# Batches overlapped, half of the probability tiles turned by VectorE and carried over DRAM, reciprocals broadcast by DMA

## The edit

The first projections, v and scores of the next batch are placed in the last two pairs of the batch before, within a layer. Of the 8 tiles of a pair, TensorE turns four (positions 2, 3, 6, 7, through one PSUM bank, copied by ScalarE alone). The other four are transposed by VectorE in blocks of 32x32, and the blocks are put in place by writing them to DRAM and reading them back, 1 MB each way for a pair. q and k are no longer stacked and doubled: a score tile is three products over 64 partitions, and the two heads of a pair use the two halves of the partitions in turn. Reciprocals are turned by VectorE, written to DRAM and read back as a broadcast, all from the same queue (SyncE's).

```diff
+        N_SC = 4
+        NB = NT // 2
         x_hi = sb("x_hi", [P, S], F32R)
         x_lo = sb("x_lo", [P, S], F32R)
-        q_st = sb("q_st", [P, 2, 2, S], F32R)
+        q_hi = sb("q_hi", [P, 2, S], F32R)
+        q_lo = sb("q_lo", [P, 2, S], F32R)
         k_sum = sb("k_sum", [P, S])
-        k_hi = sb("k_hi", [P, 2, 2, S], F32R)
-        k_lo = sb("k_lo", [P, 2, 2, S], F32R)
-        v_tok = sb("v_tok", [P, T, HP // 2 * P])
+        k_hi = sb("k_hi", [P, 2, S], F32R)
+        k_lo = sb("k_lo", [P, 2, S], F32R)
...
-        prob_t = sb("prob_t", [P, 2, 2, T, S])
+        prob_t = sb("prob_t", [P, 3, T, 2, P])
+        blocks = sb("blocks", [P, 2, 4, T, 2, 2, Q])
+        moved = sb("moved", [P, 4, T, 2, 2, Q])
...
+        rec_out = nc.dram_tensor("rec_out", (2, 2 * T, 4, Q), F32, kind="Internal").ap()
+        crossing = nc.dram_tensor("crossing", (2, 4, P, 4 * P), F32, kind="Internal").ap()
...
+        psS = (psS0, psS1, psS2, psS3)
...
+        v_first = (psS2, psS3, psT, psB)
+        v_bank = (psA, psB, psA, psA, psA, psB, psA, psB)
+        v_at = {(0, 6): 4, (2, 2): 5, (2, 4): 6, (5, 2): 7}
+        v_next = {(6, 6): 0, (7, 2): 1, (7, 4): 2, (7, 6): 3}
+        ff_bank = (psB, psA, psA, psB)
+        ff1_at = {(3, 2): 0, (3, 4): 1, (3, 6): 2, (4, 2): 3}
+        MOVES, TURNS = (0, 1, 4, 5), (2, 3, 6, 7)
...
+                def move_blocks(w):
+                    sp.wait_ge(s_blk, blk_count)
+                    for b in range(4):
+                        sp.dma_start(crossing[w % 2, b],
+                                     blocks[:, w % 2, b].rearrange("p c h t i -> p (c h t i)"))\
+                          .then_inc(s_sent[b], 16)
+                    sp.reg_add(blk_count, blk_count, 4)
+                    sp.wait_ge(s_pv, pv_count)
+                    for b in range(4):
+                        sp.wait_ge(s_sent[b], sent_count)
+                        sp.dma_start(moved[b * Q:(b + 1) * Q].rearrange("p a c h t i -> p a (c h t i)"),
+                                     crossing[w % 2, b].rearrange("(a j) x -> j a x", a=4))\
+                          .then_inc(s_mov[b], 16)
+                    sp.reg_add(pv_count, pv_count, 1)
+                    sp.reg_add(sent_count, sent_count, 16)
+                def spread_rec(w):
+                    sp.wait_ge(s_rect, rect_count)
+                    for a in range(4):
+                        sp.dma_start(rec_out[w % 2, :, a, :], rec_t[a * Q:a * Q + 2 * T, :]).then_inc(s_rsent, 16)
+                    sp.reg_add(rect_count, rect_count, 1)
+                    sp.wait_ge(s_rsent, rsent_count)
+                    for h, r in enumerate(halves):
+                        sp.dma_start(rec_row[r, :].rearrange("p (t q) -> p t q", t=T),
+                                     rec_out[w % 2].rearrange("(t h) a i -> h t (a i)", h=2)[h].unsqueeze(0)
+                                     .to_broadcast([DH, T, P])).then_inc(s_rrow, 16)
+                    sp.reg_add(rsent_count, rsent_count, 64)
...
+                    pool.wait_ge(s_khi, it * HP + p + 1)
+                    pool.tensor_tensor(k_lo[:, p % 2, :], k_sum[:], k_hi[:, p % 2, :].bitcast(F32),
+                                       ALU.subtract).then_inc(s_klo, 1)
...
-                def widen():
-                    rec_turns.wait()
-                    r_turns.wait()
-                    pool.tensor_copy(rec_wide[:], rec[:].rearrange("p (a t) -> p t a", t=T).unsqueeze(3)
-                                     .to_broadcast([P, T, 2, DH])).then_inc(s_wide, 1)
...
-                def k_double(it, p):
-                    for a, r in enumerate(halves):
-                        act.wait_ge(s_khi, (it * HP + p) * 2 + a + 1)
-                        act.activation(k_hi[halves[1 - a], p % 2, a, :], k_hi[r, p % 2, a, :].bitcast(F32),
-                                       ACT.Copy).then_inc(s_kdup, 1)
+                    act.activation(q_hi[:, p % 2, :], psA[:], ACT.Identity, bias=u_col[:, p % HP:p % HP + 1])\
...
-                def r_out(it, w):
-                    act.wait_ge(s_r, it * HP + w + 1)
-                    act.wait_ge(s_attn, it * HP + w + 1)
-                    act.activation(rec_row[:], psB[:], ACT.Copy).then_inc(s_rc, 1)
...
-                def copy_even(it, j):
-                    w, a, t = j // 8, j % 8 // T, j % T
-                    act.wait_ge(s_T, it * NT + j + 1)
-                    act.activation(prob_t[:, w % 2, a, :, t * P:(t + 1) * P],
-                                   psT[0].rearrange("p (c q) -> p c q", c=T), ACT.Copy).then_inc(s_ca, 1)
+                def copy_turned(it, j):
+                    w, s = j // 8, j % 8
+                    act.wait_ge(s_T, it * NB + w * 4 + TURNS.index(s) + 2)
+                    act.activation(prob_t[:, 2 if s >= 4 else w % 2, :, s % 2, :],
+                                   psT.rearrange("p (c q) -> p c q", c=T), ACT.Copy).then_inc(s_ca, 1)
...
+                def turn_blocks(it, j):
+                    w, t, h = j // 8, j % 8 // 4, j % 2
+                    if j % 8 == 0:
+                        dve.wait_ge(s_pv, it * HP + w + 1)
+                    dve.wait_ge(s_exp, it * NT + j + 1)
+                    dve.transpose(blocks[:, w % 2, :, :, h, t, :].rearrange("p b c i -> p c b i"),
+                                  prob[:, j % N_PROB, :].rearrange("p (c b i) -> p c b i", c=T, b=4))\
+                        .then_inc(s_blk, 1)
...
+                def turn_rec(it, p):
+                    dve.wait_ge(s_rec, it * HP + p + 1)
+                    dve.transpose(rec_t[:], rec_and[:]).then_inc(s_rect, 1)
...
+                        if s in MOVES:
+                            turn_blocks(it, j)
+                        if j + AHEAD < NT or more:
+                            least(it, j + AHEAD)
+                        if s == 1 and (w + 1 < HP or more):
+                            k_high(it, w + 1)
+                        if s == 2 and (w + 1 < HP or more):
+                            q_low(it, w + 1)
...
                 def scores(it, j):
-                    w, a, t = j // 8, j % 8 // T, j % T
-                    if j % T == 0:
-                        pe.wait_ge(s_qlo, (it * HP + w) * 2 + a + 1)
-                        pe.wait_ge(s_kdup, (it * HP + w) * 2 + a + 1)
-                        pe.wait_ge(s_klo, (it * HP + w) * 4 + 2 * a + 2)
-                    if j >= 3:
+                    w, t = j // 8, j % 8 // 2
+                    if t == 0:
+                        pe.wait_ge(s_qlo, it * HP + w + 1)
+                        pe.wait_ge(s_klo, it * HP + w + 1)
+                    if j >= N_SC:
                         pe.wait_ge(s_max, it * NT + j - 2)
-                    q = q_st[:, w % 2, a, t * P:(t + 1) * P]
-                    pe.matmul(psS[j % 3][:], q, k_hi[:, w % 2, a, :], start=True, stop=False)
-                    pe.matmul(psS[j % 3][:], q, k_lo[:, w % 2, a, :], start=False, stop=True)\
-                        .then_inc(s_S, 1)
+                    q = slice(t * P, (t + 1) * P)
+                    for i, (left, right) in enumerate(((q_hi, k_hi), (q_hi, k_lo), (q_lo, k_hi))):
+                        for a, r in enumerate(halves):
+                            mm = pe.matmul(psS[(j + a) % N_SC][:], left[r, w % 2, q], right[r, w % 2, :],
+                                           start=(i == 0), stop=(i == 2))
+                            if i == 2:
+                                mm.then_inc(s_S, 1)
                 def transposes(it, j):
+                    n_turn = it * NB + j // 8 * 4 + TURNS.index(j % 8)
                     pe.wait_ge(s_exp, it * NT + j + 1)
-                    if j >= 2:
-                        pe.wait_ge((s_ca, s_cv)[j % 2], it * (NT // 2) + j // 2 + 1)
+                    pe.wait_ge(s_ca, n_turn + 1)
                     for n in range(T):
-                        mm = pe.transpose(psT[j % 2][:, n * P:(n + 1) * P],
+                        mm = pe.transpose(psT[:, n * P:(n + 1) * P],
                                           prob[:, j % N_PROB, n * P:(n + 1) * P], ident[:])
                     mm.then_inc(s_T, 1)
-                def prob_v(it, w, n):
+                def prob_v(it, w):
                     p = (w - 1) % HP
-                    if n == 0:
-                        pe.wait_ge(s_ca, it * (NT // 2) + 4 * w + 1)
-                        pe.wait_ge(s_cv, it * (NT // 2) + 4 * w + 1)
-                        if w == 1:
-                            pe.wait_ge(s_y1, it + 1)
-                        else:
-                            pe.wait_ge(s_attn, it * HP + w + 1)
-                    for a, r in enumerate(halves):
-                        c = slice(p % 4 * P + a * DH, p % 4 * P + (a + 1) * DH)
-                        mm = pe.matmul(psV[r, :], v_tok[:, n, c], prob_t[:, p % 2, a, n, :],
-                                       start=(n == 0), stop=(n == T - 1))
-                    if n == T - 1:
-                        mm.then_inc(s_pv, 1)
```

(192 more changed lines are left out.)

401 lines of the change are left out of this document (174 added, 227 removed).

## The program it belongs to

```python
for i in range(4):                                   # layers; x is (4, 512, 128)
    q, k, val = split(h @ W_qkv[i])                  # 16 heads of 64
    kr = r @ W_r[i]
    AC = einsum('bqhd,bkhd->bhqk', q + u, k)
    BD = einsum('bqhd,khd->bhqk', q + v, kr)
    prob = softmax((AC + BD) / 8, axis=-1)
    vec = einsum('bhqk,bkhd->bqhd', prob, val)
    h = layer_norm(h + vec @ W_o[i], ...)
    h = layer_norm(relu(h @ W_ff1[i] + b_ff1[i]) @ W_ff2[i] + b_ff2[i], ...)
# afterwards: adaptive layer norm and the mixture of experts (not touched)
```

## Baseline

| quantity | value |
|---|---|
| median of three runs | 2535.68 us |
| profiled execution, its time / its span | 2527.1 us / 2525.2 us |
| mean granted TensorE clock | 0.975 |
| TensorE (PE) busy | 2377.4 us, 94% |
| weight loads (PEld) busy | 1641.1 us, 65% |
| VectorE (DVE) busy | 1752.0 us, 69% |
| ScalarE (ACT) busy | 1773.4 us, 70% |
| GpSimd (POOL) busy | 930.2 us, 37% |
| DMA | 27.44 MB, mean 11 GB/s |

### Its profile

One profiled execution on the slowest core, in us unless ns is written; L12 is line 12 of the kernel. 1 busy time (PEld: TensorE's weight loads), 2 busy tenths in 40 slices (PEclk: granted clock), 3 DMA queues, 4 the chain that ended last, 5 costly groups with the idle time before them and its releaser, 6 DMA issues. The chain is left out here.

```text
span 2525.2 us, 45701 instructions
## 1 busy us (share of the span) xinstructions
PE 2377.4 (94%) x13516; PEld 1641.1 (65%) x13516; DVE 1752.0 (69%) x4418; ACT 1773.4 (70%) x3701; POOL 930.2 (37%) x806
## 2 busy tenths in 40 slices
PE   7999999998999999999999999989989999987998
PEld 3667666665666666665666666656666666656997
DVE  6768777676767676777767677767767776775124
ACT  5768777786867686877868686768768686844452
POOL 5434343433434344434334343425333443422000
PEclk8999999999999999999999999999999999998999
DMA  2000000001000000000000000000000000030000
GB/s 79 14 12 1 2 1 1 2 9 35 5 12 1 2 1 2 1 35 10 10 8 1 2 1 2 1 35 9 10 8 1 2 1 2 1 93 2 1 0 18
DMA packets 36409, 27.44 MB, mean 11 GB/s; under 512 B 10744, under 2 KB 32640, under 8 KB 35584
## 3 DMA queue, kind: packets, MB, share of 16 engines
q1 hardware_dynamic: 36096, 23.64, 3.4%
HBM read 22.59 MB, written 1.05 MB: 9 GB/s over the span
## 5 line engine op out<-in xcount | busy, mean ns | idle before, releaser
L738 DVE CUSTOM_DVE_ANT_0 prob<-bank,kr_bias 128x512 f32<-128x512 f32 x1024 | 693.7, 684 | 420.8 <-PE bank L922 413.8
L615 ACT ACTIVATE prob<-prob,neg_max 128x512 f32<-128x512 f32 x1024 | 738.1, 721 | 338.6 <-DVE neg_max L738 316.9
L526 POOL TENSOR_TENSOR k_lo<-k_sum,k_hi 64x512 fp32r<-64x512 f32 x512 | 654.7, 1279 | 533.4 <-DVE k_hi L731 503.3
L930 PE MATMUL bank<-ident,prob 128*128 128x128 f32 x4096 | 612.7, 273 | 20.8 <-DVE prob_t L745 18.9
L930 PEld LDWEIGHTS bank<-ident,prob 128*128 128x128 f32 x4096 | 499.5, 140 | 171.4 <-issue 28.7
L947 PE MATMUL bank<-prob_t,v_tok 128*64 128x512 f32 x2064 | 500.7, 609 | 0.8 <-DVE prob_t L745 0.8
L921 PE MATMUL bank<-k_hi,q_st 128*128 128x512 f32 x1024 | 481.2, 470 | 0.1
L922 PE MATMUL bank<-k_lo,q_st 128*128 128x512 f32 x1024 | 402.6, 393 | 0.0
L745 DVE COPY prob_t<-bank 128x512 f32<-128x512 f32 x512 | 351.2, 686 | 20.6 <-PE bank L930 20.6
L622 ACT ACTIVATE prob_t<-bank 128x512 f32<-128x512 f32 x512 | 300.1, 586 | 51.2 <-PE bank L930 48.4
L534 POOL COPY rec_wide<-rec 128x512 f32<-128x512 f32 x128 | 78.9, 616 | 631.7 <-DVE rec L751 631.7
(11 more groups left out here) (173 smaller groups left out, 2909.5 us busy)
## 6 DMA issues: line engine op xcount, KB each, us to landing
prob_t<-in_L_attn_W_qkv SPq DMA_DIRECT2D x4, 1024.0 KB, 4.9
o_w<-in_L_attn_W_o SPq DMA_DIRECT2D x5, 512.0 KB, 3.7
f_w<-in_L_attn_W_ff SPq DMA_DIRECT2D x10, 256.0 KB, 2.7
kr_feat<-in_L_attn_W_r SPq DMA_DIRECT2D x4, 512.0 KB, 3.2
prob_t<-in_L_attn_W_qkv SPq DMA_DIRECT2D x4, 512.0 KB, 5.9
kr_bias<-in_L_ffn_W SPq DMA_DIRECT2D x1, 2048.0 KB, 8.7
kr_bias<-in_L_ffn_W SPq DMA_DIRECT2D x4, 512.0 KB, 9.7
h_tok<-in_L_attn_x SPq DMA_DIRECT2D x4, 256.0 KB, 4.2
```

Of the source, the lines that this page charges most:

```text
L526: pool.tensor_tensor(k_lo[to, p % 2, a, :], k_sum[r, :], k_hi[r, p % 2, a, :].bitcast(F32), ALU.subtract)\
L615: act.activation(prob[:, j % N_PROB, :], prob[:, j % N_PROB, :], ACT.Exp, scale=-1.0, bias=neg_max[:, j % N_PROB:j % N_PROB + 1], accum_ou ...
L738: dve.tensor_tensor_reduce(prob[:, j % N_PROB, :], psS[j % 3][:], kr_bias[:, 2 * w + a, :], -SCALE, 3e38, ALU.add, ALU.min, neg_max[:, j % ...
L930: mm = pe.transpose(psT[j % 2][:, n * P:(n + 1) * P], prob[:, j % N_PROB, n * P:(n + 1) * P], ident[:])
```

## A guess before measuring

TensorE was taken to bound the attention. Pairs falling from 16.4 to 14.7 us save 218 us and twelve joins 60 us: 2536 - 278 = 2258 us, rounded up for DMA to 2270 us, range 2120 to 2480 us.

## Timing with the edit

Faster: a run takes 1.2% less time than it did.

The changed kernel takes 2505.6 us (median of four runs, 2503.05 to 2509.47) against 2534.72 us before, a ratio of 0.9884 with a 95% interval of 0.9858 to 0.991. It gained 29 us where 265 us were forecast, and lies above the upper end of the stated range, 2480 us.

What follows compares the result with a forecast made beforehand.

Steps and rivals of the forecast that it cites:

- The work that leaves TensorE: Attention, per pair of heads: 1.4 us of transposes, 0.35 us of reciprocal turning and 1.1 us of scores saved, from 16.4 us.
- The twelve joins between batches: Between batches: each join loses the 3.4 us gap before the projection and the slow start behind it, about 5 us, 60 us.
- the wait for the bank: Transposes at positions 3 and 7 wait for ScalarE's copy of the tile before, estimated at 0.6 us each after hidden work.
- The bound: In the attention, TensorE bounds the kernel: busy 94% of the span, the other engines 70% at most.
- transposes of the tiles: Half of the transposes leave TensorE: 4 x 0.35 = 1.4 us saved a pair.
- scores: A pair's scores go from 16 matmuls to 24 over half the rows, filling 12 slots and saving 1.1 us.
- turning of the reciprocals: This work leaves TensorE, saving 0.35 us a pair.
- Halves side by side: Score matmuls over half the rows run two at once, as the column halves of the product with v do; 24 fill 12 slots.
- The DRAM trip, the rival: Single-queue DRAM trip takes over 17 us a pair instead of 14; TensorE waits, kernel about 2620 us; slower overall: 0.14.
- VectorE and ScalarE do not set the pace by their work: In a pair, VectorE at about 12 us loses two half-width operations, ScalarE loses more; neither sets the pace.
- TensorE as the limit: TensorE sets a pair's time, so work taken off it shortens the pair from 16.4 to 14.7 us, waits included.

## Afterwards

### Why the prediction was wrong

**The main cause.** The change freed TensorE of work, but less than forecast, and the way in which it was arranged gave most of the freed time back. In a batch of eight pairs of heads TensorE's busy time fell from 128.35 to 113.08 us, 15.3 us. Its idle time rose from 5.2 to 12.6 us, and 9.8 of these 12.6 us are waits for the one PSUM bank that all turned tiles now share, and that ScalarE cleared only after its next exponential. TensorE waited 173.8 us for those copies in 168 waits. With the two ScalarE operations exchanged, and nothing else, that wait fell to 69.5 us and the kernel from 2506 to 2422 us. A further 53 us were lost at the eight branches back between batches that the new kernel still has: with the loop written out it took 2453 us. Both together gave 2376 us.

**The steps that failed.** Two terms carry most of the miss. The work that leaves TensorE was put at 2.85 us a pair of heads and was 1.9 us: 120 us in 128 pairs. The twelve joins between batches were to win 60 us by overlap; the overlap won an estimated 29 us, and a stop at the branch back, which stays at eight of the twelve and which the prediction took for a gap that overlap fills, took 53 us: 84 us in all. The rest is smaller: the wait for the bank measured 174 us where the sum had 154, and the three changes of layer, put at nothing, cost 10 us. These are some 234 us, with roundings left out, and the measured time lies 236 us above the forecast. The kernel did become faster, as forecast. The one way to a longer time that the prediction names, a trip over DRAM of over 17 us a pair, did not happen.

**The trace gives the same total.** From the batch that is under way at 160 us to the last one there are twelve steps from batch to batch within a layer and three across a change of layer. A step within a layer became 7.9 us shorter where no branch lies in it (133.6 to 125.7 us): 95 us. The eight branches took back 53 us. The three steps across a layer became longer, from 461.6 to 471.5 us (the first of them is 570.8 to 724.7 us in the trace before, 547.4 to 704.9 us after): 10 us. That leaves 32 us, and the trace has 2071.8 - 2037.2 = 34.6 us between the first and the last of these steps. With an eighth of the DRAM traffic the three took 462.8 us, so most of these 10 us come with the traffic; by what way stays open. Open is also the loss of some 17 us at the two ends of the run, where the profiled spans differ by only 17.5 us.

**The bound was right, the price of the work freed was wrong.** The prediction took 2.85 us of TensorE's work off a pair (1.4 for the transposes, 1.1 for the scores, 0.35 for the reciprocals). The busy time fell by 15.3 / 8 = 1.9 us. The distances between starts, added up over the same two batches without the idle time, give these us a pair:

| work of TensorE | before | after | won | forecast |
|---|---|---|---|---|
| transposes of the tiles | 3.36 | 2.16 | 1.20 | 1.4 |
| scores | 4.41 | 3.69 | 0.72 | 1.1 |
| turning of the reciprocals | 0.43 | 0 | 0.43 | 0.35 |
| product with v | 3.74 | 3.61 | 0.13 | 0 |
| all other matmuls | 4.12 | 4.67 | -0.55 | 0 |

The prediction had priced the new arrangement at distances from a dense stream of the old one: 0.275 us for a score matmul and 0.35 us for four transposes. In the new order a pair of score tiles takes 0.90 us where it stands in a dense stream, not 3 x 0.275 = 0.83 us, and four transposes 0.41 or 0.58 us, by what follows them; over the batch these are 0.92 and 0.54 us. The 0.35 us were low for the kernel before too, where four transposes took 0.42 us in the mean. The same projections and feed-forward matmuls, now spread in small groups between others, occupy 0.55 us a pair more, which the prediction put at nothing. That the breaking up of the stream is the reason is read from the distances; no run tried another order of TensorE's work. This term is the step with the largest error.

**Halves side by side: right.** That two products over 64 rows, in the two halves of the partitions, run at once was argued from the product with v, whose two column halves do so in the kernel before. From 200 to 560 us the trace after has 180 of one kind, each 0.50 us long, in 46.0 us of busy time. Such a pair of products occupies 0.31 us in the mean (3.69 us in 12), where 0.275 us were forecast. The Trainium skill, page "TensorE: Matmul & The Clock Gate", section "Part 3: Packing small matmuls — row/col tiling", says that matmuls on different row groups overlap in this way; the trace agrees, by those numbers.

**The wait for the single bank: right in size, incomplete in cause.** 1.2 us a pair were put into the sum, two waits of 0.6 us; 173.8 / 128 = 1.36 us were measured, in fewer and longer waits (168 of 1.03 us in the mean, where the sum had 256). The prediction does not speak of the order of ScalarE's two operations. In the kernel before the copy stood first, and in the new one the exponential. That order alone was worth 84 us, so it was in part luck that the size came out near: with the copy first the same wait is 0.54 us a pair. The page "TensorEngine Tiling (Array Packing)" of the Trainium skill, section "PSUM Bottleneck", warns that after packing the copy out of PSUM may become the limit and advises to use both ScalarE and VectorE for it. Here the length of ScalarE's copy (0.59 us) did not change, but the copying went from two engines and two banks to one of each, and TensorE's waits for copies of turned tiles went from 18.9 to 173.8 us. The trace agrees in that; a copy by both engines was not tried in the new kernel.

**The joins: wrong.** 60 us were to be won from twelve joins between batches, 5 us each, by losing the gap of 3.4 us before the projection and the slow start behind it. TensorE's waits of that kind in the kernel before were these:

```profile
PE bank L405 <- issue: 49.7, 12, 5.9
```

They are twelve, of 3.4 to 5.9 us, and no instruction ends them. The kernel before has a loop over four batches in each of four layers, so it branches back twelve times, at just these places, and in each gap its trace has packets on the queues that fetch instructions. So they look like the stop at a branch, and not like a lack of work that placing the next batch earlier would fill; no run altered the kernel before to show it. The new kernel takes one batch of each layer out of the loop and keeps eight branches back. Where none is left, the idle time of a batch that is no wait for the bank fell from 5.2 to 2.8 us, which would be 29 us in twelve joins. At each of the eight VectorE now stops for 3.4 to 5.3 us without waiting for any instruction, the clock falls to half behind it for 7 to 10 us, and a batch takes 53 / 8 = 6.6 us more than with the loop written out. Written out, the loop has none of these stops. With an eighth of the DRAM traffic the longest stop was 2.8 us. That the stop is the loading of code, slowed by the traffic, fits both runs, and in each of the eight stops the trace has a packet on a queue that fetches instructions, 2.1 to 2.5 us before VectorE goes on. That the packet is VectorE's own is not shown. The Trainium skill, page "Runtime: NRT & Kernel Launch", section "Instruction fetch mechanics", says that a taken branch whose target lies outside the loaded pages forces a fetch by DMA before execution goes on; by it the stop should vanish with the branch, and the runs agree.

**The DRAM trip, the rival: not there.** The strongest way to the other side was a trip of over 17 us a pair. TensorE waited 3.1 us for moved tiles in the whole run. With an eighth of the bytes the kernel gained 21 us, and the trace puts it at the branches between batches and, by 9 us, at the changes of layer. Carrying half of the tiles over DRAM was close to free in the pairs and cost some 21 us between batches and layers.

**VectorE and ScalarE do not set the pace by their work: right.** They are busy 86 and 80 us of a batch of 125.7 us. With the long block of products with v, behind which VectorE stands idle for over 4 us, split in two, the kernel took 2509 us, as before the split.

**TensorE as the limit: right before, only half right after.** With one of three score products left out, an estimated 118 us of its work, the changed kernel took 2499 us. In the traced run TensorE's idle time grew by 57 us (the waits for the copy to 209.4 us), and its busy time fell by only 50 us, for the mean granted clock fell from 0.960 to 0.931. A sum that subtracts work from the busiest engine did not hold here, where that engine had begun to wait.

### What to carry to other kernels

When work is taken off the engine that sets the pace, look first at what will make it wait next: count the buffers between it and its partners, and put the operation that frees a buffer ahead of the one that merely fills another. Price the new order with the distances of short groups, not with those of the dense stream that it replaces. A branch back is not free: before a gap at a join is counted as won by overlap, see whether any instruction ends it, and compare with the loop written out, above all where DMA traffic is heavy.

### What the runs showed of the hardware

VectorE's transpose of a 128x512 tile in blocks of 32x32, with permuted output, takes 0.70 us, about as much as VectorE's copy out of PSUM (0.69 us). Moving 1 MB out to DRAM and back within each pair kept DMA busy about half of the time (0.55 of the 16 engines at 151 GB/s) and left the durations of ScalarE's exponential (721 ns before and after) and VectorE's least value (684 and 674 ns) as they were. A branch back stopped VectorE for up to 5.3 us with that traffic and 2.8 us with an eighth of it. TensorE stood still for 3.4 to 5.9 us at the twelve branches back of the kernel before, one of whose batches has a DMA share of 0.02. Less work on TensorE can come with a lower clock and no gain: the mean was 0.931 in the traced run with one score product left out, 0.960 in the changed kernel, and 0.978 in the one with the copy first and the loop written out, which is also the fastest. What the same matmuls occupy depends on what stands around them: four transposes took 0.35 us ahead of score matmuls in the kernel before, and 0.41 to 0.58 us in the changed one.
